# Two expert shares from one tanh of half the logits' difference, and the last block's routing in smaller pieces over more tile steps

### What is the reference?

```python
def ffn(x, Wr, Wg, Wu, Wd):                # x is layer-normed; E = 8, K = 2, D = F = 256
    probs = softmax(x @ Wr, axis=-1)
    topk_w, topk_idx = top_k(probs, 2)
    topk_w = topk_w / sum(topk_w, axis=-1)
    output = zeros_like(x)
    for i in range(8):
        w_i = sum(topk_w * (topk_idx == i), axis=-1)
        h = silu(x @ Wg[i]) * (x @ Wu[i])
        output = output + w_i * (h @ Wd[i])
    return output
x = x + self_attention(layernorm(x))
x = x + cross_attention(layernorm(x), ctx_512)
x = x + ffn(layernorm(x))
```

### What does the change do?

The shares of the two chosen experts are exp(l0) and exp(l1) over their sum. With d = l1 - l0 they are 0.5 - 0.5 tanh(d/2) and 0.5 + 0.5 tanh(d/2). The kernel after keeps, for each token, the second logit's distance behind the first (the maximum was taken off already), and takes one tanh of all 16 tiles' distances in tile step 14 on ScalarE; VectorE makes both shares from it in step 15. The exponential, the sum, the reciprocal and the product of every block go away, as do one masked pick and one sum over it. The comparison now reads the logits less their maximum, not the exponentials. The additions that count tokens per expert now wait on one another one by one.

For the last block the pieces stand in other tile steps. Compare is in step 3 (was 4, with the sum of ranks), the rank sum in 4, the choice in 5, the positions on TensorE still in 6, and the slots in 7 (was 6). The scatters are in GpSimd's steps 6 to 9 (were 5 to 8). The late table was in two steps, 7 and 8; it is now in five, 8 to 12, with the rows ready in step 11 and the experts in step 12, each with a signal of its own.

```diff
--- before.py
+++ after.py
@@ -228,7 +228,7 @@
         wr = s4("wr", [P, KD, E])
         ew = s4("ew", [P, 4, E])
         emax = s4("emax", [P, 4])
-        esum = s4("esum", [P, 4])
+        behind = s4("behind", [P, NT])
         rank = s4("rank", [P, 4, E])
         compared = Space(nc, s4.at)
         cmpa, cmpb = s4("cmpa", [P, 4, E, E]), s4("cmpb", [P, 4, E, E])
@@ -346,10 +346,11 @@
         c_sum, c_inv, c_exn, c_ctxv, c_cn, c_co, c_xc = (
             sem("c_sum"), sem("c_inv"), sem("c_exn"), sem("c_ctxv"), sem("c_norm"), sem("c_out"), sem("c_x"))
         w_hi, w_lo = sem("w_high"), sem("w_low")
-        r_route, r_rstd, r_xhat, r_xT, r_xTs, r_log, r_exp, r_pos, r_table = (
-            sem("route"), sem("r_rstd"), sem("r_xhat"), sem("r_xT"), sem("r_xTs"), sem("r_logits"), sem("r_exp"), sem("r_pos"),
+        r_route, r_rstd, r_xhat, r_xT, r_xTs, r_log, r_tanh, r_pos, r_table = (
+            sem("route"), sem("r_rstd"), sem("r_xhat"), sem("r_xT"), sem("r_xTs"), sem("r_logits"), sem("r_tanh"), sem("r_pos"),
             sem("r_table"))
         r_tab = sem("r_tab")
+        r_shares = sem("r_shares")
         t_xT, t_xh, t_xl, t_proj, t_silu, t_gu, t_hT, t_hh, t_hl, t_down, t_y, t_comb, t_place = (
             sem("t_xT"), sem("t_xhigh"), sem("t_xlow"), sem("t_proj"), sem("t_silu"), sem("t_gu"), sem("t_hT"), sem("t_hhigh"),
             sem("t_hlow"), sem("t_down"), sem("t_y"), sem("t_comb"), sem("t_place"))
@@ -366,12 +367,13 @@
                 table[0:1, shift + run[0]:shift + run[-1] + 1], engines=[e.engine], min_val=0, max_val=most,
                 skip_runtime_bounds_check_because="the table's rows and experts are bounded by the shapes")[1]
 
-        RK = 26
+        RK = 23
         TAB = 7
-        ROUTE_AT = {"stats": 6, "norm": 7, "T": 9, "logits": 10, "max": 10, "exp": 11, "rank": 11, "pos": 12, "slots": 13}
+        ROUTE_AT = {"stats": 6, "norm": 7, "T": 9, "logits": 10, "max": 10, "rank": 11, "pos": 12, "slots": 13}
         AHEAD = 6
-        ROUTE_LAST = {"stats": -1, "norm": 0, "T": 1, "logits": 2, "max": 2, "exp": 3, "rank": 4, "pos": 6, "slots": 6}
-        LAST_SCATTERS = {5: (0, 1), 6: (2, 3), 7: (4, 5), 8: (6, 7)}
+        ROUTE_LAST = {"stats": -1, "norm": 0, "T": 1, "logits": 2, "max": 2, "rank": 3, "pos": 6, "slots": 7}
+        TANH_AT = 14
+        LAST_SCATTERS = {6: (0, 1), 7: (2, 3), 8: (4, 5), 9: (6, 7)}
         COMBINES = {EARLY_DONE + n: c for n, c in ((5, (0, 1)), (6, (2, 3)), (7, (4, 5)), (8, (6, 7, 8)), (9, (9, 10, 11)))}
 
         def mm(e, o, l, r, start, stop):
@@ -849,7 +851,7 @@
                 last.then_inc(r_log, 1)
 
             def route_pos(b):
-                w.wait_ge(r_route, RK * b + 17)
+                w.wait_ge(r_route, RK * b + 14)
                 if b < 3:
                     w.wait_ge(c_rm, min(12 * (b + 2) + AHEAD, 48))
                 mm(e, pos_bank(b)[:, 32:64], C("tri"), chosen[:, :, :].rearrange("p t n -> p (t n)"), True, False)
@@ -948,7 +950,7 @@
             x_T(1)
             for i in range(tiles + 2):
                 if i < tiles:
-                    w.wait_ge(r_table, part_of(i) + 1)
+                    w.wait_ge(r_table, (1, 3)[part_of(i)])
                     if i in RUNS:
                         at.update(zip(RUNS[i], load_run(e, eoff, RUNS[i], (E - 1) * WE)))
                     gate_up(i, at[i])
@@ -1254,7 +1256,7 @@
                 other = ew[:, :, :].rearrange("p t (o j) -> p t o j", o=1).broadcast_to([P, 4, E, E])
                 lower = C("before").rearrange("p (o i j) -> p o i j", o=1, j=E).broadcast_to([P, 4, E, E])
                 at = RK * b
-                w.wait_ge(r_exp, b + 1)
+                w.wait_ge(r_route, at + 5)
                 e.tensor_tensor(cmpa[:, :, :, :], other, mine, ALU.is_gt)
                 e.tensor_tensor(cmpb[:, :, :, :], other, mine, ALU.is_equal).then_inc(r_route, 1)
                 w.wait_ge(r_route, at + 6)
@@ -1275,26 +1277,19 @@
                     e.memset(before[:, 0, :], 0.0)
                 else:
                     e.tensor_copy(before[:, 0, :], before[:, 4, :])
-                e.scalar_tensor_tensor(ew[:, :, :], rank[:, :, :], 2.0, ew[:, :, :], ALU.is_lt, ALU.mult).then_inc(r_route, 1)
+                e.scalar_tensor_tensor(pick[1][:, :, :], rank[:, :, :], 1.0, ew[:, :, :], ALU.is_equal, ALU.mult).then_inc(r_route, 1)
                 w.wait_ge(r_route, at + 10)
                 e.tensor_tensor(before[:, 1, :], before[:, 0, :], chosen[:, 0, :], ALU.add)
-                e.tensor_reduce(esum[:, :], ew[:, :, :], AX, ALU.add).then_inc(r_route, 1)
-                w.wait_ge(r_route, at + 11)
-                e.tensor_tensor(before[:, 2, :], before[:, 1, :], chosen[:, 1, :], ALU.add)
-                e.reciprocal(esum[:, :], esum[:, :]).then_inc(r_route, 1)
-                w.wait_ge(r_route, at + 12)
-                e.tensor_tensor(before[:, 3, :], before[:, 2, :], chosen[:, 2, :], ALU.add)
-                e.tensor_tensor(ew[:, :, :], ew[:, :, :], per_tile(esum), ALU.mult).then_inc(r_route, 1)
-
-            def rank_shares(b):
-                at = RK * b
-                w.wait_ge(r_route, at + 13)
-                e.tensor_tensor(before[:, 4, :], before[:, 3, :], chosen[:, 3, :], ALU.add)
-                for k in range(2):
-                    e.scalar_tensor_tensor(pick[k][:, :, :], rank[:, :, :], float(k), ew[:, :, :], ALU.is_equal, ALU.mult).then_inc(r_route, 1)
-                for k in range(2):
-                    w.wait_ge(r_route, at + 14 + k)
-                    e.tensor_reduce(share[:, 4 * b:4 * b + 4, k], pick[k][:, :, :], AX, ALU.add).then_inc(r_route, 1)
+                e.tensor_reduce(behind[:, 4 * b:4 * b + 4], pick[1][:, :, :], AX, ALU.add).then_inc(r_route, 1)
+                for t in range(1, 4):
+                    w.wait_ge(r_route, at + 10 + t)
+                    e.tensor_tensor(before[:, t + 1, :], before[:, t, :], chosen[:, t, :], ALU.add).then_inc(r_route, 1)
+
+            def shares():
+
+                w.wait_ge(r_tanh, 1)
+                for k, sign in enumerate((-0.5, 0.5)):
+                    e.tensor_scalar(share[:, :, k], behind[:, :], sign, 0.5, ALU.mult, ALU.add).then_inc(r_shares, 1)
 
             def route_slots(b):
                 at = RK * b
@@ -1302,19 +1297,19 @@
                 base = C("ebase")
                 w.wait_ge(r_pos, b + 1)
                 e.tensor_tensor(slot[:, :, :], pos, in_tiles(base, 4), ALU.add).then_inc(r_route, 1)
-                w.wait_ge(r_route, at + 18)
+                w.wait_ge(r_route, at + 15)
                 for k in range(2):
                     e.scalar_tensor_tensor(pick[k][:, :, :], rank[:, :, :], float(k), slot[:, :, :], ALU.is_equal, ALU.mult).then_inc(r_route, 1)
                 for k in range(2):
-                    w.wait_ge(r_route, at + 19 + k)
+                    w.wait_ge(r_route, at + 16 + k)
                     e.tensor_reduce(slotf[:, :, k], pick[k][:, :, :], AX, ALU.add).then_inc(r_route, 1)
-                w.wait_ge(r_route, at + 22)
+                w.wait_ge(r_route, at + 19)
                 e.tensor_scalar(mxhat[:, :, D], C("rows2"), 2.0 * 4 * P * b, None, ALU.add).then_inc(r_route, 1)
                 e.tensor_copy(mxhat[:, :, D + 1], slotf[:, :, 0]).then_inc(r_route, 1)
                 e.tensor_copy(index[:, 4 * b:4 * b + 4, :], slotf[:, :, :]).then_inc(r_route, 1)
 
             def route_count(b):
-                w.wait_ge(r_route, RK * b + 25)
+                w.wait_ge(r_route, RK * b + 22)
                 n = CAP // P
                 count = pos_bank(b)[:, 64:64 + E].rearrange("p (n o) -> p n o", o=1)
                 if b == EARLY - 1:
@@ -1373,6 +1368,8 @@
                 e.tensor_tensor(gap[:, :], starts[:, 1:2 * E + 1], stops[:, :], ALU.subtract).then_inc(r_tab, 1)
                 w.wait_ge(r_tab, TAB + 3)
                 e.tensor_scalar(spans[:, E:2 * E], spans[:, E:2 * E], 1.0 / P, None, ALU.mult).then_inc(r_tab, 1)
+
+            def late_past():
                 w.wait_ge(r_tab, TAB + 4)
                 upto_of(spans[:, :], 2 * E)
                 w.wait_ge(r_tab, TAB + 5)
@@ -1380,21 +1377,30 @@
                 w.wait_ge(r_tab, TAB + 6)
                 past_of(TILES[1], 2 * E)
 
+            late = slice(FIRST[1], FIRST[1] + TILES[1])
+            late_cols = slice(COLS[1], COLS[1] + TILES[1])
+
+            def late_gaps():
+                w.wait_ge(r_tab, TAB + 7)
+                e.tensor_scalar(own[:, late], C("iota"), float(P), C("part"), ALU.mult, ALU.add)
+                e.tensor_tensor(pastgap[:, :, :], past[:, :, :], in_tiles(gap[:, :], TILES[1]), ALU.mult).then_inc(r_tab, 1)
+                w.wait_ge(r_tab, TAB + 8)
+                e.tensor_reduce(rowf[:, :], pastgap[:, :, :], AX, ALU.add).then_inc(r_tab, 1)
+
             def late_rows():
-                n, cols = TILES[1], slice(COLS[1], COLS[1] + TILES[1])
-                mine = slice(FIRST[1], FIRST[1] + n)
-                w.wait_ge(r_tab, TAB + 7)
```

(45 more changed lines are left out.)

### Where does the old version spend its time?

One profiled execution on the slowest core, in us unless ns is written; L12 is line 12 of the kernel. 1 busy time (PEld: TensorE's weight loads), 2 busy tenths in 40 slices (PEclk: granted clock), 3 DMA queues, 4 the chain that ended last, 5 costly groups with the idle time before them and its releaser, 6 DMA issues.

```text
span 672.3 us, 14930 instructions
## 1 busy us (share of the span) xinstructions
PE 601.7 (89%) x5522; PEld 452.4 (67%) x5522; DVE 498.5 (74%) x1197; ACT 339.6 (51%) x1178; POOL 250.2 (37%) x226
## 2 busy tenths in 40 slices
PE   2786989998899999999999999999988888899980
PEld 1465777777778766676766766767655677788860
DVE  3899799998366797737987489874798877655574
ACT  1277899999573024741157212671238735455540
POOL 2104000000003853833447734667346413734330
PEclk9897999998799999999999999999997999999995
DMA  8599990000000000000000120002127212433366
GB/s 285 167 338 338 335 319 3 2 2 1 1 2 17 17 0 3 2 1 17 1 1 2 64 63 1 2 1 71 42 81 235 64 48 78 145 108 98 112 217 221
DMA packets 40679, 58.96 MB, mean 88 GB/s; under 512 B 15040, under 2 KB 35136, under 8 KB 39968
## 3 DMA queue, kind: packets, MB, share of 16 engines
q1 hardware_dynamic: 35536, 47.25, 22.8%
q0 software_dynamic: 3408, 9.34, 3.8%
q10 hardware_dynamic: 1664, 1.41, 0.7%
HBM read 46.56 MB, written 29.40 MB: 113 GB/s over the span
## 4 chain that ended last, share of the span: by engine, by line
PE 66%; DVE 18%; ACT 9%; issue 4%; DMA 3%; ACTq 0%; SPq 0%; DVEq 0%
PE bank L378 57%; PE bank L387 9%; ACT ex L1640 2%; ACT kbd L1630 2%; DVE x L1552 2%; DMA lncol<-in_L_attn_ln_kv_b 1%; DVE nmax L1064 1%; DMA gb<-results 1%; DVE wlo L1486 1%; DVE m L1163 1%; DVE yr L1026 1%; DVE hvar L1031 1%; ACT ex L1750 1%; DVE newton L1045 1%; DVE newton L1047 1%
## 5 line engine op out<-in xcount | busy, mean ns | idle before, releaser
L1898 POOL TENSOR_TENSOR r<-m,m 128x512 f32<-128x512 f32 x80 | 104.5, 1331 | 101.6 <-DVE m L1163 87.7
L1163 DVE TENSOR_TENSOR m<-bank,cst 128x512 f32<-128x512 f32 x192 | 122.1, 685 | 25.7 <-PE bank L378 21.0
L1750 ACT ACTIVATE ex<-bank,nmax 128x64 f32<-128x64 f32 x256 | 73.4, 341 | 27.7 <-DVE nmax L1452 27.7
L378 PE MATMUL bank<-xth,wbh 128*128 128x512 f32 x192 | 80.0, 417 | 0.0
L378 PE MATMUL bank<-xth,wbl 128*128 128x512 f32 x192 | 75.3, 392 | 0.0
L378 PE MATMUL bank<-xtl,wbh 128*128 128x512 f32 x192 | 75.0, 390 | 0.0
L1733 ACT ACTIVATE qc<-bank 128x512 f32<-128x512 f32 x32 | 17.4, 595 | 98.8 <-PE bank L378 98.8
L378 PE MATMUL bank<-wop,qc 128*128 128x256 f32 x256 | 62.3, 389 | 0.0
L1945 POOL DMA_INDIRECT results<-ys,place x39 | 37.9, 971 | 62.5 <-ACT ys L1825 60.7
L378 PEld LDWEIGHTS bank<-wop,qc 128*128 128x128 f32 x256 | 46.6, 189 | 14.7 <-issue 8.1
L1640 ACT ACTIVATE ex<-bank,nmax 128x64 f32<-128x64 f32 x256 | 54.5, 358 | 2.6 <-DVE nmax L1064 2.5
(11 more groups left out here) (245 smaller groups left out, 1420.7 us busy)
## 6 DMA issues: line engine op xcount, KB each, us to landing
slots<-in_fill SPq DMA_DIRECT2D x1, 17544.0 KB, 65.2
xs<-slots SPq DMA_DIRECT2D x39, 129.0 KB, 2.2
gb<-results SPq DMA_DIRECT2D x16, 256.0 KB, 3.7
wo_s<-in_L_xattn_Wo SPq DMA_DIRECT2D x1, 2048.0 KB, 18.6
wq_s<-in_L_xattn_Wq SPq DMA_DIRECT2D x1, 2048.0 KB, 11.9
wraw<-in_L_ffn_Wg SPq DMA_DIRECT2D x8, 256.0 KB, 3.8
wraw<-in_L_ffn_Wu SPq DMA_DIRECT2D x8, 256.0 KB, 4.0
wraw<-in_L_ffn_Wd SPq DMA_DIRECT2D x8, 256.0 KB, 4.6
```

Source lines behind the costliest of these rows:

```text
L378: return e.matmul(o, l, r, start=start, stop=stop, skip_group_check=True)
L1163: last = e.tensor_tensor(m4[n % 2][m][:, :].rearrange("p (b s) -> p b s", s=S), products[half][:, :].rearrange("p (b s) -> p b s", s=S), t ...
L1750: last = e.activation(ex[b % 4][:, h * 64:(h + 1) * 64], score_banks(b)[odd][:, n * 64:(n + 1) * 64], ACT.Exp, bias=nmax[b % 4][:, 4 * odd ...
L1898: last = e.tensor_tensor(rope[n % 6][half][:, :], m4[n % 2][first][:, :], m4[n % 2][second][:, :], op)
```

### What were the times without the change?

| what | value |
|---|---|
| time before, median of 3 runs | 677.04 us (676.82 to 677.63) |
| the profiled execution | 674.06 us |
| its span | 672.3 us |
| TensorE busy | 601.7 us (89%) |
| VectorE busy | 498.5 us (74%) |
| ScalarE busy | 339.6 us (51%) |
| GpSimd busy | 250.2 us (37%) |
| chain that ended last | PE 66%, DVE 18%, ACT 9%, issue 4%, DMA 3% |

### Faster or slower?

Change in run time: -0.35%.

The changed kernel took 674.96 us (median of 6 runs, 674.19 to 676.00), the kernel before 677.01 us (6 runs). The ratio is 0.9965, 95% interval 0.9953 to 0.9977: faster by 0.35%, small but clear of the noise. By the ratio that is 2.4 us, by the medians 2.05 us, in place of the 4.0 us of the prediction; 674.96 us lies at the slow end of the predicted range (671.4 to 674.9).

The account below looks back on a forecast made before the run. TensorE was taken to set the pace where the change acts most, the last block's routing beside the first expert tiles. Sum: 677.0 - 4.9 - 0.4 + 1.0 + 0.3 = 673.0 us, 8 in 10 between 671.4 and 674.9.

Parts of the forecast that it names:

- Nearly all of the 4.9 us of waits come back: First expert tiles, last block's routing: TensorE's waits for ScalarE's table loads and VectorE's routing vanish, giving nearly all 4.9 us.
- Tile 17 comes 1 us late: Tile 17's load waits for all eight scatters; TensorE wants it at about 586.2 us, gets it about 587: 1 us lost.
- Tanh may cost two table loads: ScalarE in the tile stage: if Tanh is not in Silu's table, about 0.9 us more; three in ten, counted 0.3 us.
- The rope stage gives 0.4 us: Block before the last, rope products to first softmax maximum: three links of about 0.2 us less, one more, gives 0.4 us.

### Why the direction was right and the gain too large

The main cause of the measured gain: TensorE no longer waits for the last block's routing in the first expert tiles. From tile step 5 to 11 it took 15.92 us instead of 20.97 us. More than half of these 5 us did not reach the total. ScalarE pauses, with nothing in the program to wait for, from 3 to 5 us after the first of the last block's scatters. This pause is in both kernels, it hides part of the waits that the change takes away, and it costs the changed kernel more. Over tile steps 3 to 14, where 28.6 us are eleven undisturbed steps and the routing's own matmuls:

| kernel | us in steps 3 to 14 | above 28.6 us |
|---|---|---|
| before, the trace without the pause | 33.7 | 5.0 |
| before, with the pause | 38.4 | 9.8 |
| changed, two traces | 35.9 and 36.3 | 7.2 and 7.7 |
| changed, routing in the old tile steps | 36.3 | 7.6 |
| changed, two table loads put back | 37.3 | 8.7 |
| changed, 50 instructions more in ScalarE's code | 35.8 | 7.2 |
| changed, scatters four steps later (the pause comes behind step 14) | 28.6 | 0.0 |

- "Nearly all of the 4.9 us of waits come back": the mechanism and the size were right, 5.05 us in the trace, and with the scatters moved four steps later, so that the pause lies elsewhere, the stretch took 28.6 us and no wait was left. The table loads' part is shown by itself: with them put back that tile step took 3.41 instead of 2.54 us. What fails is to add this to the total. Like for like, with the pause in both, before needs 38.4 us and the changed kernel 36.1 us: 2.3 us.
- The step that failed is that the prediction took the one trace of before as typical and read the stretch from it. That trace held no pause. Its execution took 674.06 us, and of the 59 executions of before that were timed beside the changed kernels the fastest took 674.97 us. In the other trace of before the pause adds 4.7 us and hides gaps of the late table, since VectorE was at work on it while ScalarE stood still. That the timed executions of before mostly have the pause fits their times, but only two were traced.
- In the changed kernel the pause adds 7.2 to 7.7 us. In the first trace TensorE is idle for 1.93 and then 2.45 us, the granted clock falls from 1.00 to 0.50, and the next step takes 4.70 instead of 2.54 us (4.22 in the second trace, at 0.50 as well). The traces of the changed kernel's variants show the fall too; the one trace of before with the pause kept 1.00. Whether before always keeps it is not shown.
- So the new tile steps, to which the prediction owed most of its sum, bring little. With the tanh alone and the routing in the old steps the kernel took 676.48 us (0.9975 of before, 0.9951 to 0.9999); the whole change took 675.73 us (0.9968, 0.9945 to 0.9991) in the same comparison, and the tile steps 3 to 14 took 36.3 us in both.
- "Tile 17 comes 1 us late": it did not. In the changed kernel the steps from 14 on are 2.54 us each. The last scatter was issued at 581.58 us, near the 581.08 us that the forecast went by. But the pause had held TensorE back, so that it wanted tile 17 only at 591.5 us and not at 586.2. With the scatters four steps later TensorE waited 7.19 us for that tile and the kernel took 682.0 us, so the limit is real and lay behind another.
- "Tanh may cost two table loads": it cost none. ScalarE's row in the changed kernel is 0.22 us right behind a copy. The next row is a Silu at 590.79 us, with no load between:

```profile
589.46 0.38 ACT L1822 ACTIVATE txh<-bank 128x256 fp32r<-128x256 f32 x1
589.72 0.22 ACT L1856 ACTIVATE behind<-behind 128x16 f32<-128x16 f32 x1
```

  The Trainium skill ("ScalarE: Activation LUTs", Table sets) says that each set holds several functions and lists tanh in more than one of them. The trace agrees: the set that serves Silu served Tanh as well.
- "The rope stage gives 0.4 us": about 0.24 us. VectorE's chain from the rope products to the first softmax maximum became shorter, but the maximum then waited for TensorE. The timeline of VectorE in the changed kernel:

```profile
495.44 1.29 DVE L1175 TENSOR_TENSOR r<-m,m 128x512 f32<-128x512 f32 x2
...
500.35 1.29 DVE L1457 TENSOR_REDUCE nmax<-bank 128x8 f32<-128x512 f32 x2 [0.29 <-PE bank L380]
```

  From the rope sum to the maximum it is 4.91 us; before it was 502.19 - 497.04 = 5.15 us.
- Not foreseen, and open: the end became longer. From the last tile step's start to the end of the span the two traces of before need 25.2 and 24.6 us, the two of the changed kernel 26.3 and 26.4 us: about 1.4 us lost. With the tanh alone and the routing in the old steps it is 26.3 us, so the new tile steps are not the reason. It shows in VectorE's wait for a load of results after the last tiles, first in the second trace of before, then in the changed kernel:

```profile
654.67 4.56 DMA gb<-results
```

```profile
653.02 5.82 DMA gb<-results
```

  Both traces of before have 5.12 and 4.56 us there, the two of the changed kernel 5.82 and 5.80 us. No run isolates why. It is also why the second traces of the two kernels have nearly the same span (674.1 and 673.9 us) while their medians differ by 1.8 us: the execution traced of before (675.92 us) was among its fastest, and which part of before spreads so was not measured.

Added up from traces, the change gives 2.3 us in the tile steps and 0.2 us in the rope stage and loses 1.4 us at the end: 1.1 us, where the times say 2.0 to 2.4 us. The last microsecond is not accounted for; it is no larger than the spread between single executions.

### What carries over to other kernels?

Before you sum up gaps from one trace, hold its time against the timed runs: an execution 3 us under the median probably lacks something that the others pay, and a gap is worth nothing where another engine's stall covers it. Take a second trace of the kernel before when the gaps to be closed are of that size. Removing the exponential, and with it two table loads of 1.28 us, from a stage that TensorE bounds was worth 0.9 us in the trace and is the best supported part of this change. Spreading VectorE's work over more steps pays only where VectorE is what ends the wait: here it closed the gaps, but more than half of that time went to the pause.

### What did the runs show of the hardware that was not expected?

- A run of eight scatters and four stores on GpSimd, issued one every 1.27 us, is followed by a stall of ScalarE of several parts (2.54, 1.01 and 1.79 us in one trace) that no dependence explains. Its first part of over 2 us begins 2.7 to 4.7 us after the first scatter has started. Seven of eight traces have it. It moved with the scatters and did not move with ScalarE's code. By which path the scatters reach ScalarE is not shown.
- GpSimd slows with it: with the scatters four steps later, one of them waited 1.07 us with no cause in the program, where 0.30 us is usual between two.
- The granted clock fell to 0.50 in the changed kernel's pause, after TensorE had been idle for 1.93 and then 2.45 us, and stayed at 1.00 in the pause of before, where its longest idle time was 1.97 us. What decides between the two was not measured. The fall made one tile step 2.2 us longer.
